# Softmax division moved from the attention output to the probabilities, ahead of their transpose

**Profiler page.** How to read it: one execution, slowest core, us unless ns; L and a number is a source line. 1 busy time by engine, 2 the same in 40 slices (tenths; PEclk the granted TensorE clock), 3 DMA queues, 4 the chain that set the end, 5 groups by cost and what they waited for, 6 DMA issues and landing times.

```text
span 12806.4 us, 500910 instructions
## 1 busy us (share of the span) xinstructions
PE 10472.2 (82%) x187900; PEld 7905.2 (62%) x187900; DVE 7819.6 (61%) x11602; ACT 9063.1 (71%) x19604; POOL 6817.9 (53%) x6194
## 2 busy tenths in 40 slices
PE   3678888888888888888888888888888888841888
PEld 2346666666666666666666666666666666631677
DVE  6456666575665667576665756666575756621754
ACT  1357777777777777777777777777777777731788
POOL 0025555656455555655555564655556565566577
PEclk7789999999999999999999999999999999975998
DMA  4235455545545554554555545555555455421454
GB/s 132 58 89 124 122 126 126 124 124 123 126 122 125 125 124 122 125 127 122 125 124 126 124 122 124 123 125 125 125 123 125 123 124 125 122 65 32 121 134 122
DMA packets 1846524, 1512.65 MB, mean 118 GB/s; under 512 B 1006688, under 2 KB 1381984, under 8 KB 1841568
## 3 DMA queue, kind: packets, MB, share of 16 engines
q1 hardware_dynamic: 1834468, 1474.31, 46.7%
q0 software_dynamic: 9216, 2.38, 0.2%
HBM read 1297.68 MB, written 178.25 MB: 115 GB/s over the span
## 4 chain that ended last, share of the span: by engine, by line
PE 44%; DVE 12%; issue 11%; ACT 10%; DVEq 8%; SPq 4%; POOL 3%; POOLq 3%; DMA 2%; ACTq 1%
PE windows L1043 10%; PE bank_small L1000 7%; PE bank_small L1057 5%; DVE bank_post L1552 5%; DVEq L1551 5%; PE windows L1017 4%; PE bank_post L971 3%; DVE prod L1608 3%; PE bank_scores L917 3%; ACT hats L1260 2%; POOL gbuf L772 2%; DVEq L1537 2%; PE bank_scores L926 2%; ACT hats L1264 2%; PE bank_post L967 2%
## 5 line engine op out<-in xcount | busy, mean ns | idle before, releaser
L1608 DVE TENSOR_TENSOR prod<-windows,wy 128x640 f32<-128x640 f32 x4032 | 3294.7, 820 | 2995.6 <-PE windows L1017 2240.6
L695 POOL TENSOR_TENSOR prod<-prod 128x768 f32<-128x768 f32 x1344 | 2468.7, 1837 | 4061.8 <-DVE prod L1608 4059.6
L1043 PEld LDWEIGHTS windows<-fx,hats 64*64 64x64 f32 x129024 | 2651.8, 138 | 1417.4 <-issue 1314.0
L1043 PE MATMUL windows<-fx,hats 64*64 64x80 f32 x129024 | 3312.9, 242 | 190.0 <-issue 61.9
L1260 ACT ACTIVATE hats<-hats,cst 128x512 f32<-128x512 f32 x4032 | 2875.3, 713 | 341.7 <-DMA hats<-sample_columns 287.6
L1264 ACT ACTIVATE hats<-hats 128x512 f32<-128x512 f32 x4032 | 2509.0, 622 | 0.5
L1552 DVE SCALAR_TENSOR_TENSOR bank_post<-xpad,lepw,bank_post 128x448 f32<-128x448 f32 x2688 | 1851.9, 689 | 222.2 <-issue 1.3
L1000 PE MATMUL bank_small<-wom,ofp 128*128 128x216 f32 x8064 | 1751.1, 354 | 65.2 <-ACT rt L1313 64.3
L697 POOL TENSOR_TENSOR prod<-prod 128x384 f32<-128x384 f32 x1344 | 1479.3, 1101 | 197.2 <-issue 7.9
L700 POOL TENSOR_TENSOR val<-prod 128x384 f32<-128x384 f32 x1344 | 1439.9, 1071 | 269.0 <-issue 229.2
L1000 PEld LDWEIGHTS bank_small<-wom,ofp 128*128 128x128 f32 x8064 | 1433.4, 194 | 121.6 <-issue 83.1
(11 more groups left out here) (196 smaller groups left out, 12334.6 us busy)
## 6 DMA issues: line engine op xcount, KB each, us to landing
hats<-sample_columns SPq DMA_DIRECT2D x2688, 336.0 KB
ksel<-k_windows SPq DMA_DIRECT2D x3136, 32.0 KB
vsel<-v_windows SPq DMA_DIRECT2D x3136, 32.0 KB
fx<-map_columns SPq DMA_DIRECT2D x64, 420.0 KB
xpad<-in_x SPq DMA_DIRECT2D x17, 1568.0 KB, 11.4
q_windows<-qb SPq DMA_DIRECT2D x112, 224.0 KB, 3.4
k_windows<-kb SPq DMA_DIRECT2D x112, 224.0 KB, 3.6
v_windows<-vb SPq DMA_DIRECT2D x112, 224.0 KB, 3.2
```

The costliest lines, as they stand in the source:

```text
L695: pool.tensor_tensor(v[:, :, 0:n], v[:, :, 0:n], v[:, :, n:2 * n], ALU.add)
L1043: last[h] = pe.matmul(o[m], hat[:, m], fx[XP * h:XP * h + XP, g, row:row + WR, :].rearrange("p r c -> p (r c)"), start=True, stop=True)
L1608: dve.tensor_tensor(o, x, w.unsqueeze(3).to_broadcast([128, 2, CP * WR, CG]), ALU.mult).then_inc(s_wm, 1)
```

**Timings so far.**

- time, median of 3: 12774.33 us (12749.07 to 12783.54)
- span of the profiled execution: 12806.4 us
- TensorE (PE) busy: 10472.2 us, 82%
- weight loads (PEld) busy: 7905.2 us, 62%
- VectorE (DVE) busy: 7819.6 us, 61%
- ScalarE (ACT) busy: 9063.1 us, 71%
- GpSimd (POOL) busy: 6817.9 us, 53%
- mean granted TensorE clock: 0.918

**Task.**

```python
kv_sel = jax.vmap(lambda t, i: t[i])(kv_pix, idx)
...
att = jnp.einsum('bpqhd,bpkhd->bphqk', q_pix * SCALE, k_sel)
att = jax.nn.softmax(att, axis=-1)
o = jnp.einsum('bphqk,bpkhd->bpqhd', att, v_sel).reshape(B, P2, W2, C)
```

**Modification.** ScalarE's exponentials also write their sums over the keys (its accumulator, one value per partition and pair of heads). A new step on VectorE, in slot 2, takes the reciprocals of those sums and scales the probabilities in place, one instruction for each pair of heads. The transpose waits for this step. The matmuls with ones go; the last step on VectorE becomes a plain copy.

```diff
-        rinv = sb("rinv", [128, W2])
+        esum = sb("esum", [128, 2])
+        rinv = sb("rinv", [128, 2])
...
             def turn(i, w):
-                pe.wait_ge(s_ex, cnt(i, P2, w + 1))
+                pe.wait_ge(s_nm, cnt(i, P2, w + 1))
...
-                for part in range(2):
-                    for m in range(2):
-                        for hd in range(HEADS):
-                            r = slice(hd * HD, (hd + 1) * HD)
-                            v = vsel[w % NKV][:, m, r] if part == 0 else const("ones")
-                            last[hd] = pe.matmul(bank_of(w)[r, part * W2:(part + 1) * W2], v,
-                                                 pt[:, hd // 2, m, (hd % 2) * W2:(hd % 2 + 1) * W2],
-                                                 start=(m == 0), stop=(m == 1))
+                for m in range(2):
+                    for hd in range(HEADS):
+                        r = slice(hd * HD, (hd + 1) * HD)
+                        last[hd] = pe.matmul(bank_of(w)[r, 0:W2], vsel[w % NKV][:, m, r],
+                                             pt[:, hd // 2, m, (hd % 2) * W2:(hd % 2 + 1) * W2],
+                                             start=(m == 0), stop=(m == 1))
...
                     ex = act.activation(pr[:, h, :], bank_of(w)[:, h * 256:(h + 1) * 256], ACT.Exp,
-                                        bias=nmx[w % 2][:, h:h + 1])
+                                        bias=nmx[w % 2][:, h:h + 1], accum_out=esum[:, h:h + 1])
...
-            def scale_heads(i, w):
+            def normalise(i, w):
+                dve.wait_ge(s_ex, cnt(i, P2, w + 1))
+                dve.reciprocal(rinv[:], esum[:])
+                dve.drain()
+                for h in range(2):
+                    last = dve.tensor_scalar(pr[:, h, :], pr[:, h, :], rinv[:, h:h + 1], None, ALU.mult)
+                last.then_inc(s_nm, 1)
+
+            def copy_heads(i, w):
                 dve.wait_ge(s_pv, cnt(i, HEADS * P2, HEADS * (w + 1)))
-                dve.reciprocal(rinv[:], bank_of(w)[:, W2:2 * W2])
-                dve.drain()
-                dve.tensor_tensor(ob[(w // NWIN) % 2][:, (w % NWIN) * W2:(w % NWIN + 1) * W2], bank_of(w)[:, 0:W2], rinv[:],
-                                  ALU.mult).then_inc(s_os, 1)
+                dve.tensor_copy(ob[(w // NWIN) % 2][:, (w % NWIN) * W2:(w % NWIN + 1) * W2],
+                                bank_of(w)[:, 0:W2]).then_inc(s_os, 1)
...
                             w = step_of(n, 5)
                             if w is not None:
-                                scale_heads(xi, w)
+                                copy_heads(xi, w)
+                            w = step_of(n, 2)
+                            if w is not None:
+                                normalise(xi, w)
                             w = step_of(n, 1)
                             if w is not None:
                                 maxes(xi, w)
```

More of the change, by code:

```diff
@@ L90, in const_layout @@
     at = 0
-    for name, n in (("ident", 128), ("ones", HD), ("mean", 128), ("centre", 128), ("posadd", 3 * S), ("kyrow", S),
+    for name, n in (("ident", 128), ("mean", 128), ("centre", 128), ("posadd", 3 * S), ("kyrow", S),
                     ("gidx", S), ("ibase", B), ("rows", WR), ("xneg", 1), ("mid", 1), ("valid", 1), ("eps", 1),
@@ L129, in constants @@
     put("ident", np.eye(128))
-    put("ones", 1.0)
     put("mean", 1.0 / C)
@@ L300, in build @@
         s_ex = sem("probs_ready")
+        s_nm = sem("probs_normalised")
         s_tr = sem("probs_turned")
@@ L303, in build @@
         s_pv = sem("pv_ready")
-        s_os = sem("heads_scaled")
+        s_os = sem("heads_copied")
         s_ol = sem("attention_plus_lepe")
```

**Outcome.** Slower: a run takes 3.1% more time than it did.

The changed kernel takes 13171.01 us (median of 4 runs, 13154.42 to 13182.22) against 12765.4 us for the kernel before in the same comparison: a ratio of 1.0309, 95% interval 1.0289 to 1.0329. It is slower by about 406 us.

What follows compares the result with a forecast made beforehand. Two limits were taken to alternate, VectorE's work and TensorE's. The terms -115 + 60 + 30 + 70 gave +45 us, slower: 12820 us, range 12660 to 12930 us; chances 0.30 faster, 0.25 the same, 0.45 slower.

Steps and rivals of the forecast that it cites:

- TensorE's saving: Half of each window's product records on TensorE go, about 0.29 us; 227 us over 784 windows, half taken: -115 us.
- VectorE's load: VectorE loses a 0.55 us reciprocal, gains small reciprocal, drain, two scalings: net 0 to +0.4 us, +60 us in all.
- The latency: New step of about 0.8 us between exponentials and transpose, plus accumulator reads: +30 us first image, +70 us other windows.
- The first image: Transposes already wait in 31 of its 49 windows, with no second-layer work to hide behind; about 1 us more each, +30 us.
- The strongest way to the other side: Scalings stream twice as fast, VectorE's load stays equal, transposes have slack; two thirds of TensorE's saving arrive, 12660 us.
- a clock that falls because the matmuls with ones are gone: Experiments' rival theory: TensorE is less dense without those matmuls, so its granted clock falls, 0.918 to 0.899; no chance given.

**Why the prediction had the direction right and the size wrong.**

The prediction was 12820 us, slower by 45 us, with a range of 12660 to 12930 us; the kernel took 13171 us, slower by 406 us and outside the range.

The main cause: TensorE issues in a fixed order, and its transpose now waits for a VectorE step that comes too late. Of the 737.9 us that TensorE stood still ahead of the transposes, 599 us came after the window's exponentials had ended; before the change it was 9 of 253.7 us. With all of VectorE's new work kept, but the transpose waiting only for the exponentials (the step was done aside: its result went to a tile that nobody reads, and the division was left out of the output), the kernel took 1.0034 of the time before. With the wait, 1.0309. The transpose's wait rose from 360.5 to 737.9 us between these two kernels, and the time by 345 us. With the transpose merely issued later, behind the next slot's window matmuls, the complete kernel took 1.0066 of the time before.

Point by point:

- **TensorE's saving, taken as 115 us, half of 0.29 us in each of 784 windows.** The removed records were less than half of the 0.58 us: 0.36 us stay. With the new step left out altogether TensorE was busy 169.5 us less than before, 0.22 us per window and not 0.29. In time, that kernel, in which the old 0.55 us reciprocal went as well, gained 154 us (0.9881). With the matmuls put back into the changed kernel, they cost only some 40 us (1.0340 against 1.0309).
- **VectorE's load, taken as +0.15 us in half of the windows, +60 us.** The instructions were priced well: up to 0.42 us for a scaling, measured 0.398 us. By these means two scalings, the small reciprocal and the copy are 0.398 x 2 + 0.157 + 0.216 = 1.17 us in place of 0.775 us, but they overlap: VectorE's busy time rose by 183 us, 0.23 us per window, inside the stated 0 to 0.4 us and above the 0.15 us used. In time the new step, done aside, cost 202 us against leaving it out, 0.26 us in every window, so that this term was too small too. All terms but the wait came to -55 us in the prediction; the runs gave +48 us (1.0034), which is about 100 us of the miss.
- **The latency, taken as 0.8 us of step and two accumulator reads, about 1 us in the windows that already waited, +100 us in all.** This is the step that failed. The mechanism was named rightly, but the term measured 345 us, 245 us more than it was given. Two things in it were wrong. The delay is not the step's own 0.86 us (the median from reciprocal to scaled): VectorE works in order, and the median from the end of the exponentials to the end of the scaling is 2.13 us, 2.49 us in slots with taps, since the weighting and two taps, 1.45 us together, stand ahead. And the windows that had waited before were not the only ones to count. Before, the transpose started a median 1.57 us after the exponentials; half of the windows had less slack than that, which does not hold a delay of 2.13 us, so windows with some slack began to wait too, and the waits went from 178 to 404.
- **The first image, taken as +30 us of that.** Its transposes waited 41 us longer in all (91.1 against 50.4 us), yet from the first to the last of its 49 final VectorE steps the time rose only from 331.2 to 336.1 us. With the step done aside it took longer still, 362.6 us, although the transposes waited less (72.4 us); the granted clock between 420 and 740 us was 0.61 there, 0.73 in the changed kernel and 0.76 before. So 31 of that kernel's 48 us lie in the first image, and why the clock was lower there is not known. Nearly all of the changed kernel's loss lies in the steady bodies, where the transpose's delay holds up window matmuls and through them VectorE's weighting (2955.5 us of waiting for them, against 2659.7 us without the wait).
- **The strongest way to the other side, TensorE's saving arriving with slack at the transposes.** The 12660 us named for it is half of the 227 us below the time before; two thirds would be 12623 us. The saving does exist without the step (0.9881), but the slack did not.

Its rivals, VectorE's load and a clock that falls because the matmuls with ones are gone, do not carry the result. All of VectorE's new work without the wait ended at 1.0034. The granted clock was 0.918 before and 0.899 after, but 0.916 with those matmuls gone and the new step left out, and putting the matmuls back into the changed kernel raised it only to 0.904, with no gain.

The clock has a part in the loss all the same. The changed kernel and the one with the step done aside have the same matmul records. Their profiled spans differ by 328 us: 54 us of that is TensorE's busy time (10512.3 against 10458.6 us, at 0.899 and 0.903), 275 us its idle time. With the transpose issued later, which gave back 327 us, it is the other way round: TensorE was busy 225 us less (10286.9 us, at 0.914) and idle 102 us less. No run held the clock while it changed the waits, so what moves the clock stays open.

That the delay arises because the step stands behind the taps is only part of the story: with the step moved ahead of the taps, the delay's median fell to 1.48 us, but TensorE still stood 778.4 us ahead of the transposes, and the kernel got slower still, 1.0537. VectorE then waited 453.6 us for ScalarE in place of 136.1 us, and the scaling itself took 589 ns in place of 398 ns; which of the two costs more, and why the transposes waited as long, was not separated.

**What to carry to other kernels.**

When a step is put between two engines that issue in fixed order, price it from the moment its input is ready to the moment the engine in between has finished, with that engine's own queue ahead of it, and compare this with the slack of every consumer, not only of those that already wait. Then test the wait by itself: do the new work aside, into a tile that nobody reads, and the time splits into load and latency; read the granted clock and TensorE's busy time beside it, since either part can contain slower matmuls. If latency is the cause, try moving the consumer later in its engine's order first: here that gave back four fifths of the loss, while moving the producer earlier made it larger.

**What the runs showed of the hardware.**

The same scaling, 128x256 from SBUF to SBUF on VectorE, took 353 ns at the median and 398 ns in the mean in the changed kernel, and 589 ns in the mean where it was placed right behind the weighting, the step that GpSimd's adds wait for. Set against GpSimd's records, the instructions of that second kernel with no GpSimd work beside them took 349 ns in the mean, those with GpSimd busy throughout 905 ns. The Trainium skill, page "SBUF — State Buffer", section "Who interferes with whom", says that VectorE and GpSimd share a pair of SBUF ports, and that a `tensor_scalar` that uses both of VectorE's pairs and a GpSimd instruction shut each other out for the whole instruction; the times here agree with one waiting for the other, though no run changed GpSimd's work to test it.

Slower matmuls can follow a wait. After 3.60 us of idle TensorE the timeline of the changed kernel has the transpose and the window matmuls at 1.12 and 1.34 us, against 0.66 and 0.78 us in an ordinary window of the same kernel, after 1.52 us of idle time:

```profile
7149.59 1.12 PE L927 MATMUL bank_scores<-cst,pr 128*128 128x128 f32 x4 [3.60 <-DVE pr L1538]
...
7150.64 1.34 PE L1042 MATMUL windows<-fx,hats 64*64 64x80 f32 x32
```

The windows view gives the granted clock (the third column from the right) of the stretch up to that transpose and of the one after it:

```profile
7145.00:7149.50 4.50, 1.00 (x50) 0.77 (x41) 3.40 (x9) 2.64 (x9) 2.98 (x4) 0.99 0.20 47
7149.50:7153.00 3.50, 3.41 (x40) 2.83 (x41) 2.47 (x6) 2.49 (x6) 0.00 (x0) 0.53 0.87 184
```

TensorE was busy for 1.00 of 4.50 us at full clock, 2.4 GHz, and then for 3.41 of the next 3.50 us with a mean granted clock of 0.53, most of it at the lower level, 1.2 GHz. Only the last 1.04 us of the 3.60 us came after the exponentials; before that, ScalarE had itself waited 1.82 us for a DMA.
